# Interleaving VectorE's output rows with statistics and counts, and a leaky step in quarters, in a fused graph-layer kernel

## What was changed

The leaky step becomes four instructions of 512 columns: a count stands after each of the first two, the guard maximum comes next, and the dense statistics (two, two and four) stand around the other two. The edge statistics move behind the reciprocal, one behind each pair of output rows; they signal by a semaphore of their own, and the dense statistics signal theirs when the dense part is done. The last dense output rows go in threes with the two counts of the second half and the degrees between them. What each instruction computes and the number of all other instructions are as before.

```diff
-            def stats_dense(s, d, i=None):
+            def stats_dense(s, d, first, last, i=None):
...
+                if last == TD:
+                    pair.then_inc(bn_done, 1)
...
-                    last = row_pair(s, d, TD + TE + t, xd[:, e, t:t + 2, :].rearrange("p r f -> p f r"))
-                last.then_inc(bn_done, 1)
+            def stats_edges(s, d, k):
...
+                if k == 3:
+                    pair.then_inc(edge_bn_done, 1)
...
+            def leaky_quarter(s, q):
+
+                yq = ybuf[:, s.buf(-1), q * 512:(q + 1) * 512]
+                done = dve.scalar_tensor_tensor(yq, yq, SLOPE, yq, ALU.mult, ALU.max)
+                if q == 3:
+                    done.then_inc(y_done, 1)
...
                 if has(i, -1):
-
-                    yb = ybuf[:, s.buf(-1), :]
                     dve.wait_ge(u_evac, s() * NQ)
-                    dve.scalar_tensor_tensor(yb, yb, SLOPE, yb, ALU.mult, ALU.max).then_inc(y_done, 1)
+                    leaky_quarter(s, 0)
                 if has(i, 2):
-                    count_pair(s, 2, 0)
-                if has(i, 1):
-                    if has(i, -1):
-                        dve.wait_ge(t_done, s() * NQ)
-                    stats_dense(s, 1, i)
+                    count_one(s, 2, 0, 0)
+                if has(i, -1):
+                    leaky_quarter(s, 1)
+                if has(i, 2):
+                    count_one(s, 2, 0, 1)
                 if has(i, -2):
                     dve.wait_ge(ss_done, s(-1))
                     dve.tensor_tensor(d2[:, 0:TD + TE], ss[:, s.buf(-2), :], guard[:, s.buf(-2), :], ALU.max
                                       ).then_inc(d2_ready, 1)
                 if has(i, 1):
-                    stats_edges(s, 1)
+                    if has(i, -1):
+                        dve.wait_ge(t_done, s() * NQ)
+                    stats_dense(s, 1, 0, 4, i)
+                if has(i, -1):
+                    leaky_quarter(s, 2)
+                if has(i, 1):
+                    stats_dense(s, 1, 4, 8, i)
+                if has(i, -1):
+                    leaky_quarter(s, 3)
+                if has(i, 1):
+                    stats_dense(s, 1, 8, TD, i)
                 dve.wait_ge(dd_ready, s(2))
                 dve.reciprocal(rd[:], dd[:]).then_inc(rd_ready, 1)
...
-                    out_edges(s, 0, TE)
                     if has(i, -4):
                         dve.wait_ge(out_stored[s.buf(-4)], s.dma(-4))
-                    out_dense(s).then_inc(f_done, 1)
+                for k in range(4):
+                    if has(i, -2):
+                        if k < 2:
+                            out_edges(s, k * 2, k * 2 + 2)
+                        else:
+                            out_dense(s, k * 2 - 4, k * 2 - 2)
+                    if has(i, 1):
+                        stats_edges(s, 1, k)
+                for k in range(2):
+                    if has(i, -2):
+                        out_dense(s, 4 + 3 * k, 7 + 3 * k)
+                    if has(i, 2):
+                        count_one(s, 2, 1, k)
+                if has(i, -2):
+                    out_dense(s, 10, 13)
                 if has(i, 2):
-                    count_pair(s, 2, 1)
+                    degrees(s, 2)
+                if has(i, -2):
+                    out_dense(s, 13, TD)
                 if has(i, 3):
                     row_masks(s, 3)
-                if has(i, 2):
-                    degrees(s, 2)
...
                 if has(i, 0):
-                    act.wait_ge(bn_done, s(1))
+                    act.wait_ge(edge_bn_done, s(1))
```

More of the change, by code:

```diff
@@ L255, in gnn_preln_kernel @@
         bn_done = sem("bn_done")
+        edge_bn_done = sem("edge_bn_done")
         sd_ready = sem("sd_ready")
@@ L746, in row_masks, with count_one @@
                                   ).then_inc(ge_done, 1)
[L748 to L755, removed]
+            def count_one(s, d, half, k):
+                if k == 0:
+                    dve.wait_ge(lk_done, s(d) * 2 + (half + 1))
+                one = dve.tensor_scalar(cjk[:, half * 2 + k, :], pe_x[:, k * RW:(k + 1) * RW],
+                                        s4f[:, bass.ds(s(d) * TE + (half * 2 + k), 1)], None,
+                                        ALU.is_equal, ALU.add, accum_out=cnt[:, half * 2 + k:half * 2 + k + 1])
+                if k == 1:
+                    one.then_inc(cnt_done, 1)
             def degrees(s, d):
@@ L768, in _ @@
             for half in range(2):
-                count_pair(Step(0, 0), 0, half)
+                for k in range(2):
+                    count_one(Step(0, 0), 0, half, k)
             degrees(Step(0, 0), 0)
@@ L772, in _ @@
             for half in range(2):
-                count_pair(Step(0, 0), 1, half)
+                for k in range(2):
+                    count_one(Step(0, 0), 1, half, k)
             dve.wait_ge(dd_ready, 1)
@@ L780, in row_pair @@
                 return dve.bn_stats(bst[:, s.buf(d, 2), at * 3:(at + 2) * 3], rows)
-            def stats_dense(s, d, i=None):
+            def stats_dense(s, d, first, last, i=None):
                 b = s.buf(d)
-                dve.wait_ge(x_loaded[b], s.dma(d) + more(i, d))
-                for t in range(0, TD, 2):
+                if first == 0:
+                    dve.wait_ge(x_loaded[b], s.dma(d) + more(i, d))
+                for t in range(first, last, 2):
                     if t == TD // 2:
                         dve.wait_ge(x_loaded2[b], s.dma(d) + more(i, d))
-                    row_pair(s, d, t, xin[:, b, t * D:(t + 2) * D].rearrange("p (r f) -> p f r", r=2))
-            def stats_edges(s, d):
+                    pair = row_pair(s, d, t, xin[:, b, t * D:(t + 2) * D].rearrange("p (r f) -> p f r", r=2))
+                if last == TD:
+                    pair.then_inc(bn_done, 1)
+            def stats_edges(s, d, k):
                 e = s.buf(d, XBUFS)
[L794 to L798, removed]
-                    last = row_pair(s, d, TD + TE + t, xd[:, e, t:t + 2, :].rearrange("p r f -> p f r"))
-                last.then_inc(bn_done, 1)
+                at = k % 2 * 2
+                if k == 0:
+                    dve.wait_ge(xs_got[e], s.dma(d, TE, XBUFS))
+                if k == 2:
+                    dve.wait_ge(xd_got[e], s.dma(d, TE, XBUFS))
+                rows_in = (xs, xd)[k // 2]
+                pair = row_pair(s, d, TD + 2 * k, rows_in[:, e, at:at + 2, :].rearrange("p r f -> p f r"))
+                if k == 3:
+                    pair.then_inc(edge_bn_done, 1)
             def stats_guard(s, d):
@@ L813, in out_edges, with out_dense @@
                                              xd[:, e, t, :], ALU.mult, ALU.add)
-            def out_dense(s):
+            def out_dense(s, first, last):
                 b = s.buf(-2)
-                for t in range(TD):
+                for t in range(first, last):
                     f = slice(t * D, (t + 1) * D)
[L820 to L825, removed]
+                    row = dve.scalar_tensor_tensor(xo[:, s.buf(-2, 2), f], ybuf[:, b, f], rd[:, t:t + 1],
+                                                   xin[:, b, f], ALU.mult, ALU.add)
+                if last == TD:
+                    row.then_inc(f_done, 1)
+            def leaky_quarter(s, q):
[3 more added lines that the diff above has]
+                    done.then_inc(y_done, 1)
+            stats_dense(Step(0, 0), 0, 0, TD, 0)
+            for k in range(4):
+                stats_edges(Step(0, 0), 0, k)
+            stats_guard(Step(0, 0), 0)
             def do(s, i):
```

## The program it belongs to

```python
deg = maximum(segment_sum(ones, dst), 1.0)
norm = deg ** -0.5
h = maximum(layernorm(x), 0.0)                  # eps 1e-5, over the 128 features
h_src, h_dst = h[src], h[dst]
msg = (h_src @ W1 + h_src * h_dst @ W2) * (norm[src] * norm[dst])
h_N = segment_sum(msg, dst) + h @ W1
y = where(h_N >= 0, h_N, 0.2 * h_N)             # the leaky step
y = y / maximum(sqrt(sum(y * y, axis=1)), 1e-12)
out = x + y
```

## The kernel as it stood

| | before |
|---|---|
| time, median of 3 runs | 988.85 us (986.76 to 989.3) |
| profiled execution: its own span | 992.8 us |
| PE busy | 746.4 us, 75% |
| DVE (VectorE) busy | 859.6 us, 87% |
| ACT (ScalarE) busy | 704.7 us, 71% |
| POOL (GpSimd) busy | 779.8 us, 79% |
| chain that ended last | POOL 67%, issue 19%, DVE 7%, ACT 3% |
| 196 gathers of `xs` | 267.9 us, mean 1,367 ns |
| 196 gathers of `xd` | 258.1 us, mean 1,317 ns |
| 196 scatters to `out` | 220.5 us, mean 1,125 ns |
| 49 leaky steps of `ybuf` | 112.6 us, mean 2,298 ns |
| 784 dense output rows `xo` | 210.0 us, mean 344 ns |

### Its profile

How to read it: one execution, slowest core, us unless ns; L and a number is a source line. 1 busy time by engine, 2 the same in 40 slices (tenths; PEclk the granted TensorE clock), 3 DMA queues, 4 the chain that set the end, 5 groups by cost and what they waited for, 6 DMA issues and landing times.

```text
span 992.8 us, 21320 instructions
## 1 busy us (share of the span) xinstructions
PE 746.4 (75%) x6104; PEld 720.4 (73%) x6104; DVE 859.6 (87%) x2731; ACT 704.7 (71%) x2944; POOL 779.8 (79%) x694
## 2 busy tenths in 40 slices
PE   1499787878887876887788788688776887788830
PEld 1399787877877876787787788678776887778830
DVE  6689999999998888889799998888788888888980
ACT  0088878888787776677687878767686677677960
POOL 2788888878888888888888888888888888887672
PEclk9999999999999987789999989878888798798975
DMA  3814564656556545564465564456445654564531
GB/s 86 271 49 153 169 234 145 238 169 209 199 161 204 189 147 166 180 216 157 154 231 186 187 219 156 146 192 219 150 149 171 209 185 152 188 208 154 179 131 59
DMA packets 68803, 172.89 MB, mean 174 GB/s; under 512 B 14383, under 2 KB 34514, under 8 KB 62434
## 3 DMA queue, kind: packets, MB, share of 16 engines
q1 hardware_dynamic: 49868, 135.41, 40.3%
q0 software_dynamic: 18816, 36.08, 11.5%
HBM read 96.89 MB, written 77.04 MB: 175 GB/s over the span
## 4 chain that ended last, share of the span: by engine, by line
POOL 67%; issue 19%; DVE 7%; ACT 3%; POOLq 1%; PE 1%; DMA 0%; SPq 0%; DVEq 0%; ACTq 0%
POOL xd L461 24%; POOL xs L461 24%; POOL out L466 16%; DVE xo L820 2%; DVE bst L780 1%; POOL sstage L477 1%; POOL stage L472 1%; ACT junk L933 1%; DVE oe L812 1%; DVE cjk L752 0%; DVE agg L840 0%; ACT hd L925 0%; DVE ybuf L865 0%; DMA out<-oe,sstage 0%; ACT junk L964 0%
## 5 line engine op out<-in xcount | busy, mean ns | idle before, releaser
L461 POOL DMA_INDIRECT xs<-in_x,stage x196 | 267.9, 1367 | 53.3 <-issue 53.3
L461 POOL DMA_INDIRECT xd<-in_x,stage x196 | 258.1, 1317 | 59.7 <-issue 59.7
L1066 PE MATMUL pt<-nident,bst 128*128 128x128 f32 x1568 | 303.2, 297 | 0.0
L1076 PE MATMUL pu<-w,ct 128*128 128x128 f32 x1568 | 221.1, 292 | 67.6 <-ACT ct L917 67.6
L1066 PEld LDWEIGHTS pt<-nident,bst 128*128 128x128 f32 x1568 | 267.6, 214 | 0.0
L466 POOL DMA_INDIRECT out<-oe,sstage x196 | 220.5, 1125 | 59.8 <-issue 58.7
L1076 PEld LDWEIGHTS pu<-w,ct 128*128 128x128 f32 x1568 | 201.4, 204 | 76.3 <-ACT ct L917 76.2
L1063 PE MATMUL pt<-ident,xin 128*128 128x128 f32 x784 | 232.5, 297 | 8.5 <-DVE bst L780 5.3
L933 ACT ACTIVATE junk<-ybuf 128x128 bf16<-128x128 f32 x784 | 234.0, 308 | 0.0
L820 DVE SCALAR_TENSOR_TENSOR xo<-ybuf,rd,xin 128x128 f32<-128x128 f32 x784 | 210.0, 344 | 0.0
L933 ACT ACTIVATION_READ_ACCUMULATOR junk<-ybuf 128x1 f32 x784 | 156.3, 199 | 0.0
(11 more groups left out here) (136 smaller groups left out, 1255.5 us busy)
## 6 DMA issues: line engine op xcount, KB each, us to landing
xin<-in_x SPq DMA_DIRECT2D x96, 512.0 KB, 4.8
out<-xo SPq DMA_DIRECT2D x48, 1024.0 KB
srow<-src_rows SPq DMA_DIRECT2D x49, 256.0 KB, 6.8
edge_rows<-oe SPq DMA_DIRECT2D x49, 256.0 KB
same<-same_segment SPq DMA_DIRECT2D x49, 128.0 KB, 6.2
xs<-in_x,stage POOLq DMA_INDIRECT x196, 2.9
xd<-in_x,stage POOLq DMA_INDIRECT x196, 7.1
out<-oe,sstage POOLq DMA_INDIRECT x196
```

The source lines that it names most:

```text
L461: pool.indirect_dma_start(out=to, out_offset=None, in_=rows, in_offset=bass.IndirectOffsetOnAxis(ap=index, axis=0), bounds_check=limit, oo ...
L1066: last = pe.matmul(pt[:, q % 2, f], mean[:, s.buf(0, 2), col:col + 1].to_broadcast([P, D]), nident[:], start=False, stop=True)
L1076: last = pe.matmul(pu[:, q % 2, f], ct[:, q % 2, f], w1[:], start=True, stop=True)
```

## Measured

Run time went down by 5.4%.

The changed kernel takes 929.8 us (median of 4 runs, 928.79 to 930.98) against 989.08 us before it on the same chip: the ratio on record is 0.9458, 95% interval 0.9409 to 0.9507, so 5.4% faster (the two medians shown, divided, give 0.9401, or 6.0%). The forecast was 945 us, with a range of 922 to 975.

A forecast was written before the change was run, and what follows sets the result against it. GpSimd was taken to bound the kernel, falling by 79 us to 910 us. VectorE then takes over at 933 us (859.6 busy, about 55 start and tail idle, 11 gaps, 7 quarters); plus 12 jitter, 945 us, range 922 to 975.

The forecast's parts named there:

- GpSimd sets the end and is held by VectorE's long two-input runs: GpSimd's gathers and scatters bound the kernel; VectorE's sixteen output rows and 2,048-column leaky step stretch 1.00 us gathers, once to 3.64 us.
- half of the transfers' 158 us over 1.00 us goes: GpSimd's three transfer groups exceed 1.00 us by 158 us in all; cutting VectorE's long runs removes half, 79 us.
- VectorE then takes over at about 933 us: VectorE sets the end: 859.6 us busy, about 55 us start and tail idle, 11 us gaps, 7 us quarters.
- both engines, near their limits, jitter against each other for another 12 us: GpSimd and VectorE, both near their limit, disturb each other; 12 us added to VectorE's 933 us.
- the leaky step goes into pieces with statistics and counts between them: On VectorE, the 2.28 us leaky run becomes quarters of about 0.6 us, with statistics and counts between.
- time held can be subtracted from GpSimd's path: The transfers' excess all lies on the path that sets the end; minus 79 us leaves GpSimd at 910 us.
- ScalarE has room for the later leaky step and edge statistics: ScalarE's slack, from waiting at the root for the guard maximum, should absorb the later leaky step and edge statistics.
- The rival: Short VectorE pieces catch gathers as often; later leaky step and edge statistics cost 15 us: 1,004 us; chance of slower 0.08.

## Afterwards

### Why the prediction was right in direction and range, and where its steps missed

The main cause: two stretches of two-input work on VectorE, the leaky instruction over 2,048 columns and the sixteen output rows in a run, held GpSimd's transfers up (43.0 and 84.0 us of their time between 100 and 900 us), and that made GpSimd slower than VectorE: its twelve transfers of a step took 18.9 us where VectorE, not yet waiting, took 17.2 us a step. Relieving either stretch was enough. Splitting the leaky instruction in four, in its old place and with nothing else changed, took the kernel to 934.76 us, a ratio of 0.9502 (0.9452 to 0.9551), of the 0.9458 (0.9409 to 0.9507) of the whole change; VectorE's wait ahead of its edge output rows, 69.5 us in 600 before, fell to 1.3 us with it.

- That GpSimd sets the end and is held by VectorE's long two-input runs: right. What 492 transfers before took over 1.00 us each was 84.0 us in transfers that ended about 0.87 us behind one of the output rows, and 43.0 us behind the leaky step; after, it was 9.5 and 29.4 us in 509 transfers. The chain that ended last went from POOL 67% to DVE 79%.
- That half of the transfers' 158 us over 1.00 us goes: right in size. The means after, 1,099, 1,065 and 1,198 ns, leave 71 us ((0.099 + 0.065 + 0.198) x 196), so 87 us went; the gathers lost 102 us, and the scatters gained 14 us.
- That VectorE then takes over at about 933 us: right, 929.8 us. Its busy time was put at 866.6 us (859.6 and 7 for the quarters) and is 870.1 us; its idle time was put at 66 us and is 57.0 us of the profiled span, so two small errors of opposite sign meet in the sum.
- That both engines, near their limits, jitter against each other for another 12 us: wrong, and this term made the forecast of 945 us too high. GpSimd ends up with slack (its gathers are through early: 127.85 us busy of 200 between 700 and 900 us), and VectorE is idle ahead of the edge rows for 1.6 us in 600.
- That the leaky step goes into pieces with statistics and counts between them: the splitting is what helps, and the instructions between are not needed. Four quarters back to back relieve the transfers as well (8.9 us of their time behind a quarter's end; 934.76 us) as four spread out with the output rows back in one run (9.0 us; 935.55 us).
- That time held can be subtracted from GpSimd's path (79 us off, 910 us left): true only down to VectorE's step, so the two remedies don't add up. With the rows interleaved and the leaky step in one piece the kernel took 941.38 us, with the quarters spread out and the rows in one run 935.55 us, and the savings, 47 and 53 us against 988.88 us for the kernel before on that chip, would add to 100 us where both give 59. Either one is enough to take the end from GpSimd (the chain that ended last is VectorE's to 65% and 77%), and then VectorE's work is the main limit. What the transfers lose behind the rows also moves when the rows do not: 84.0 us before, 57.8 us with the quarters in the old place, 34.7 us with two more statistics instructions a step.
- That VectorE's waits play no part: they were left out of the prediction, and what they cost stays open. The traces of two steps show a feedback (a scatter frees the buffer, the row run starts 1.06 us after the edge rows do, and a gather beneath it is held for 3.11 or 4.41 us in all). But twelve transfers took 18.9 us between 60 and 260 us, before VectorE waited, and 19.7 us from 260 to 860 us, with the waits, so by this comparison the waits account for 0.8 us a step at most, and 1.7 us of GpSimd's lag behind VectorE's 17.2 us was there without them. With two additional statistics instructions a step on VectorE, work that nobody uses, the kernel got faster, 957.39 us, ratio 0.9731 (0.9681 to 0.9782), and the wait ahead of the edge rows fell from 69.5 to 2.2 us; but there the transfers lost less behind the rows from the start (3.2 us against 15.9 us between 60 and 260 us), where neither kernel waits. So how much is held depends on how the two engines' work lies against each other; the feedback itself is not shown by that run. A kernel with more buffers for the edge rows, which would take the wait itself away, was not tried.
- That ScalarE has room for the later leaky step and edge statistics: right. VectorE waited 2.6 us for ScalarE's squares between 300 and 900 us.
- The rival, that short pieces catch each gather as often as a long run: it fell. The mean transfer went from 1.295 to 1.117 us.
- The guard maximum ahead of the dense statistics, as the only change, did nothing: 987.42 us, ratio 0.9997 (0.9941 to 1.0054). Beside interleaved rows its place may matter: with those, the leaky step in one piece and the late maximum, VectorE waited 14.5 us in 600 for the root.

### What to carry to other kernels

Where GpSimd issues transfers and its records have some far over their usual time, look for the VectorE instruction that ended just before they did; cutting one long two-input instruction into four cost VectorE about 11 us of busy time here and gave 5.0%. Where two engines' steps lie within some ten per cent of each other (18.9 and 17.2 us here), relief of the slower one pays only down to the step of the other; so the gains of two remedies don't add, and a run with additional work on the engine believed free tells more than a sum. Before pricing a hold per instruction, look at several steps: beneath the same run of sixteen rows, a gather that began 0.75 us into it took 1.00 us in one step, and one that began 0.74 us into it took 4.41 us in the next.

### What the runs showed of the hardware

An indirect transfer of GpSimd that met the single leaky instruction ended 0.87 us after that instruction (the median of 39 transfers in 42 steps before, which took 1.83 to 2.20 us); beside batch statistics it keeps 1.00 us. The Trainium skill, page "SBUF — State Buffer", section "SBUF: two separate sides", says that VectorE and GpSimd share a pair of ports under an exclusive lock which the holder keeps for its whole instruction, and that a VectorE instruction with two SBUF inputs takes it only against a GpSimd operation that reads SBUF. The leaky instruction, with its hold to the end and its relief by the split, agrees with the lock; what a transfer's instruction reads, no run here shows. The same page of the Trainium skill, section "A bandwidth-pool intuition that's wrong (but worth ruling out)", puts the release of a blocked transfer about 115 ns after VectorE's end in its own example; here the record of the transfer ended 0.87 us after, which need not be the same event.

Not expected: instruction ends do not always let a transfer in. Sixteen rows, each adding about 0.27 us, held a gather through some thirteen of them (390.32 to 394.73, the run from 389.58 to 393.87), while a step earlier a gather passed through the same run in 1.00 us (370.62 to 371.62, the run from 369.87 to 374.15), and four quarters of about 0.6 us let a gather through in 1.18 us. What decides it was not isolated.
